# Attention, linear layer and two layer norms on one core: another order of query pairs, and changes to the first and last steps

## The diff under test

There are five parts. The second and third head group take the pairs in the order 0, 7, 1, 6, 2, 5, 3, 4 instead of 6, 0, 7, 1, 5, 2, 3, 4. At the start, the load of `w_kva` has a semaphore of its own: TensorE turns the twelve blocks of `w_qa` when that weight is there, then the four of `w_kva`, then the first token tile, and the tail of `w_kva` last. `project_key` of the third token tile of a chunk stands one fill later. The last tile of all is normalised by VectorE with mean and inverse deviation, in place of ScalarE with a scale and a shift, and GpSimd leaves out the two small operations that make the shift.

```diff
-        KEY_BEHIND = (2, 0, 2, 0)
+        KEY_BEHIND = (2, 0, 3, 0)
...
-            sp.dma_start(wa_rows[:, 3, :], w_kva[0:C]).then_inc(wa_loaded, 16)
+            sp.dma_start(wa_rows[:, 3, :], w_kva[0:C]).then_inc(kva_loaded, 16)
...
-            pe.wait_ge(ident_loaded, 16)
-            pe.wait_ge(wa_loaded, 32)
-
-            for k in range(KH):
-                for o in range(4):
-                    mm = pe.transpose(m.bank[4 + k][:, o * P:o * P + P], wa_rows[:, o, k * P:k * P + P], m.ident[:, :])
-                mm.then_inc(wa_turned, 1)
-            pe.wait_ge(tail_loaded, 16)
-            for k in range(KH):
-                mm = pe.transpose(TR[:, k * DR:k * DR + DR], wa_tail[0:DR, k * P:k * P + P],
-                                  m.ident[0:DR, 0:DR])
-            mm.then_inc(wa_turned, 1)
...
+            def turn_compress(o, k):
+                return pe.transpose(m.bank[4 + k][:, o * P:o * P + P], wa_rows[:, o, k * P:k * P + P], m.ident[:, :])
+
+            pe.wait_ge(ident_loaded, 16)
+            pe.wait_ge(wa_loaded, 16)
+            for k in range(KH):
+                for o in range(KR):
+                    turn_compress(o, k)
+            pe.wait_ge(kva_loaded, 16)
+            for k in range(KH):
+                turn_compress(KR, k).then_inc(wa_turned, 1)
+            turn_x(None, 0)
+            pe.wait_ge(tail_loaded, 16)
+            for k in range(KH):
+                mm = pe.transpose(TR[:, k * DR:k * DR + DR], wa_tail[0:DR, k * P:k * P + P],
+                                  m.ident[0:DR, 0:DR])
+            mm.then_inc(wa_turned, 1)
...
-            turn_x(None, 0)
             pe.wait_ge(wa_copied, KH)
...
-PAIR_ORDER = [[6, 0, 7, 1, 5, 2, 3, 4]] * 3 + [[4, 7, 3, 6, 2, 5, 1, 0]]
+PAIR_ORDER = [[6, 0, 7, 1, 5, 2, 3, 4]] + [[0, 7, 1, 6, 2, 5, 3, 4]] * 2 + [[4, 7, 3, 6, 2, 5, 1, 0]]
...
             def store_out(u):
-                sp.wait_ge(applied, u + 1)
+                if u < NT - 1:
+                    sp.wait_ge(applied, u + 1)
+                else:
+                    sp.wait_ge(applied_last, 1)
...
                 nc.gpsimd.tensor_tensor(inv_z[b], safe_z[b], half, ALU.pow).then_inc(z_inv, 1)
+                if u == NT - 1:
+                    return
                 pool.wait_ge(z_inv, u + 1)
...
+            def apply_last(u):
+                b = u % 4
+                dve.wait_ge(z_inv, u + 1)
+                nc.vector.tensor_scalar(z[b], z[b], mean_z[b][:, 0:1], inv_z[b], ALU.subtract, ALU.mult
+                                        ).then_inc(applied_last, 1)
```

More of the change, by code:

```diff
@@ L172, in prepare_phase @@
         wa_loaded = sem("wa_loaded")
+        kva_loaded = sem("kva_loaded")
         wa_turned = sem("wa_turned")
@@ L361, in _ @@
             load_x(0, 0)
-            pool.wait_ge(wa_loaded, 32)
+            pool.wait_ge(wa_loaded, 16)
+            pool.wait_ge(kva_loaded, 16)
             load_x(0, 1)
@@ L1237, in attention_phase @@
         applied = sem("applied")
+        applied_last = sem("applied_last")
         out_stored = [sem(f"out_stored{b}") for b in range(4)]
@@ L1679, in _ @@
             for what, *at in STEPS:
+                if what == "apply" and at[0] == NT - 1:
+                    continue
                 if what == "centre":
@@ L2050, in _ @@
                     z_statistics(*at)
+                elif what == "apply" and at[0] == NT - 1:
+                    apply_last(*at)
 def build(nc, x, w_qa, q_ln, w_qb, w_kva, kv_ln, w_kvb, w_o, ffn_w, ffn_scale, ffn_bias,
```

## What the kernel has to compute

```python
# x: (1, 2048, 512); H=16 heads, QLR=384, KVLR=128, DN=DV=128, DR=64
cq  = rms_norm(x @ w_qa.T, q_ln)                      # (2048, 384)
q   = (cq @ w_qb.T)  -> 16 heads of 128 + 64; rope on the 64
ckv = x @ w_kva.T                                      # (2048, 128 + 64)
k_pe = rope(ckv[..., 128:])                            # shared by all heads
kv  = (rms_norm(ckv[..., :128], kv_ln) @ w_kvb.T)      -> k_nope, v per head
scores = (q_nope @ k_nope.T + q_pe @ k_pe.T) * 192 ** -0.5, causal
out = softmax(scores) @ v, heads joined, @ w_o.T       # (2048, 512)
y = layernorm(x + out)
result = layernorm(y + y @ (weight * scale).T + bias)
```

## Where the time went without the edit

| what | us |
|---|---|
| time, median of 3 runs (1620.33 to 1621.62) | 1621.12 |
| profiled execution, its own time | 1623.73 |
| profiled execution, span of the core | 1622.0 |
| PE busy, DVE busy | 1583.1 (98%), 1453.1 (90%) |
| ACT busy, POOL busy | 1118.6 (69%), 995.3 (61%) |
| PE busy in 20 us from the start | 11.11 |
| PE busy in 22 us to the end | 14.06 |
| PE busy from 480 to 530 us (within the first two groups) | 50.00 |
| idle of PE from 480 to 1250 us that a release ended | 3.5 in all |
| load of `w_qa`: issued at 1.32, issue to landing | 4.9 |
| load of `w_kva`: issued at 1.79, issue to landing | 6.3 |

### Profiler output for the unedited kernel

One profiled execution on the slowest core, in us unless ns is written; L12 is line 12 of the kernel. 1 busy time (PEld: TensorE's weight loads), 2 busy tenths in 40 slices (PEclk: granted clock), 3 DMA queues, 4 the chain that ended last, 5 costly groups with the idle time before them and its releaser, 6 DMA issues.

```text
span 1622.0 us, 26880 instructions
## 1 busy us (share of the span) xinstructions
PE 1583.1 (98%) x8085; PEld 1339.7 (83%) x8085; DVE 1453.1 (90%) x2707; ACT 1118.6 (69%) x2082; POOL 995.3 (61%) x1001
## 2 busy tenths in 40 slices
PE   7999999999999999999999999999999999999887
PEld 6778888888888888888888888888888888888766
DVE  4666999998999999999999899999999999999996
ACT  5664676766667676766777676766767777776674
POOL 4333566666666666566666566665656766666796
PEclk9999999999999999999999999999999999999899
DMA  8994321222321412223212322123123112111332
GB/s 252 358 341 138 116 72 66 92 66 92 121 74 40 147 43 85 72 85 130 85 59 73 124 72 85 53 79 125 65 72 114 49 59 66 53 46 60 123 98 91
DMA packets 116441, 163.94 MB, mean 101 GB/s; under 512 B 13648, under 2 KB 88144, under 8 KB 114640
## 3 DMA queue, kind: packets, MB, share of 16 engines
q1 hardware_dynamic: 111440, 146.05, 27.3%
q0 software_dynamic: 4864, 16.26, 3.1%
HBM read 101.19 MB, written 61.08 MB: 100 GB/s over the span
## 4 chain that ended last, share of the span: by engine, by line
PE 88%; POOL 3%; DMA 3%; DVE 2%; issue 1%; ACT 1%; SPq 0%; DVEq 0%; POOLq 0%; ACTq 0%
PE rows L1507 24%; PE bank L1507 12%; PE rows L1549 8%; PE bank L1525 7%; PE bank L1528 7%; PE bank L1526 7%; PE rows L1470 4%; PE bank L1470 4%; PE rows L424 3%; PE bank L1549 3%; PE bank L1483 2%; PE rows L1483 2%; DMA wq<-wq_dram 2%; PE rows L1569 1%; POOL split_p L1740 1%
## 5 line engine op out<-in xcount | busy, mean ns | idle before, releaser
L1740 POOL TENSOR_TENSOR split_p<-pool,split_p 128x512 fp32r<-128x512 f32 x544 | 704.5, 1296 | 436.0 <-ACT split_p L1636 434.5
L1636 ACT CAST split_p<-pool 128x512 fp32r<-128x512 f32 x544 | 338.4, 622 | 111.4 <-PE bank L1528 81.6
L1919 DVE TRANSPOSE_TENSOR_REDUCE parts<-pool 128x16 f32<-128x512 f32 x544 | 377.2, 693 | 0.0
L1912 DVE TENSOR_TENSOR pool<-bank,pool 128x512 f32<-128x512 f32 x544 | 368.2, 677 | 2.2
L1629 ACT ACTIVATE pool<-pool 128x512 f32<-128x512 f32 x544 | 342.5, 630 | 19.3 <-DVE pool L1912 17.8
L1507 PE MATMUL rows<-q_c,key_c 128*128 128x512 f32 x1089 | 310.7, 393 | 0.0
L1624 ACT COPY pool<-rows 128x512 f32<-128x512 f32 x320 | 186.2, 582 | 91.6 <-PE rows L1507 91.6
L1507 PEld LDWEIGHTS rows<-q_c,key_c 128*128 128x128 f32 x1089 | 198.3, 188 | 36.3
L1507 PE MATMUL rows<-q_pe,key_pe 128*128 128x512 f32 x726 | 224.7, 391 | 1.3 <-DMA q_pe<-pe_dram 1.3
L1525 PE MATMUL bank<-split_p,val 128*128 128x512 f32 x544 | 218.5, 402 | 1.3 <-ACT o_sum L1642 1.3
L1528 PE MATMUL bank<-split_p,val 128*128 128x512 f32 x544 | 213.1, 392 | 3.7 <-POOL split_p L1740 3.7
(11 more groups left out here) (202 smaller groups left out, 2419.2 us busy)
## 6 DMA issues: line engine op xcount, KB each, us to landing
q_pe<-pe_dram SPq DMA_DIRECT2D x128, 128.0 KB, 2.6
y_dram<-y SPq DMA_DIRECT2D x62, 256.0 KB, 2.1
cq<-cq_dram SPq DMA_DIRECT2D x19, 768.0 KB, 4.8
y<-y_dram SPq DMA_DIRECT2D x48, 256.0 KB, 3.3
pe_dram<-by_sin SPq DMA_DIRECT2D x32, 256.0 KB, 2.2
pe_dram<-by_cos SPq DMA_DIRECT2D x32, 256.0 KB, 2.2
cq_more<-cq_dram SPq DMA_DIRECT2D x10, 768.0 KB, 5.0
table<-table_dram SPq DMA_DIRECT2D x56, 128.0 KB, 2.7
```

The source lines that it names most:

```text
L1636: nc.scalar.copy(split_p[:, n % 2, 0, :], slot(n)).then_inc(p_hi, 1)
L1740: nc.gpsimd.tensor_tensor(split_p[:, n % 2, 1, :], slot(n), stored(split_p[:, n % 2, 0, :]), ALU.subtract).then_inc(p_lo, 1)
L1912: nc.vector.tensor_tensor(slot(n), MAXES, slot(n), ALU.add).then_inc(shifted, 1)
L1919: nc.vector.tensor_reduce(parts[:, t, :], in_blocks(slot(n)), AX.X, ALU.add, apply_transpose=True).then_inc(summed, 1)
```

## A guess before measuring

TensorE was taken to bound the attention phase; 1621.1 + 13.4 (waits for `wo`) + 1 (clock) - 1.5 (start) - 0.7 (end) = 1633.3 us. Predicted 1633 us, 8 times in 10 between 1627 and 1639 us.

## Measured

Run time went up by 0.54%.

The changed kernel takes 1629.87 us in the median of 4 runs (1628.49 to 1631.84), against 1621.23 us (1620.33 to 1621.62) before: 8.6 us slower, ratio 1.0054 with a 95% interval of 1.0042 to 1.0065. The execution shown here took 1629.27 us, its span is 1627.6 us. The span is 5.6 us longer than that of the profiled execution before, which took 1623.73 us, 2.5 above the median of its kernel; the medians differ by 8.6.

A forecast was written before the change was run, and what follows sets the result against it.

The forecast's parts named there:

- the wait is lost in full: Attention phase: TensorE is busy without a gap from 480 to 530 us, so any wait in its fixed order costs fully.
- The size of one wait: Starts of second and third group: `wo` load 10.3 us less 3.6 us of work, 6.7 us each, 13.4 us in all.
- 1 us for the clock: Behind the waits for `wo`: a wait this long may cost some TensorE clock, 1 us added.
- has little to give back: Attention phase: new order keeps the same work, and only 3.5 us of released idle stood from 480 to 1250 us.
- 1.5 us off at the start: First steps: twelve of sixteen transposes can run from 6.2 us and the tail's 0.7 us leaves the path; 1.5 us saved.
- 0.7 us off at the end: Last tile: waiting for two small operations and ScalarE's 0.81 us shrinks to one VectorE pass; 0.7 us saved.
- The moved `project_key` as worth nothing measurable: `project_key`, moved one fill later: claimed to have no measurable effect on the time.
- The other outcome that was named: Group starts: `wo` lands before the first `y` is due, leaving about 1617 us; any faster result was given 0.08.

## Review

### Why the prediction was right, and where it was off

The prediction was 1633 us, slower by 12, for 1629.87 measured, slower by 8.6. Its direction and its cause held, and several of its terms did not. That the sum came as near as it did is in part luck: the waits were taken 4.9 us too long in all and the slow clock 2.9 us too short.

The main cause of the loss: TensorE waits at the starts of the second and third head group for the reload of the output weights `wo`, because the new order puts the work of only two key tiles, 4.4 us, between the issue of that reload and its first use, and the load needs 8.2 to 8.9 us. With the new order kept and the two reloads left out (both groups then use the first group's weights) the kernel took 1618.56 us instead of 1629.87, so the reload costs 11.3 us. The new order alone, put into the kernel before, took 1630.89 us against 1621.31. With pair 1 first (four key tiles, and one projection between) and the reload kept it took 1619.23 us: 9.1 us of work then stand between issue and first use. What counts is the distance from issue to use, not that a short pair leads.

Point by point:

- That the wait is lost in full, since TensorE is busy without a gap: it holds. The first output projection `y` of a group is late by 3.9 and 4.6 us, its matmuls run slow for another 1.7 and 2.2 us, and the four sum to 12.4 us. From the reload of `wq` in the first group to the last reload of `wo` the changed kernel needs 1250.5 - 398.8 = 851.7 us, the one before 1243.0 - 401.3 = 841.7: 10.0 more; the difference of 2.4 to the 12.4 is in the fourth point.
- The size of one wait, forecast as 10.3 us of load less two slots of 1.81 us (a slot is the work on one key tile), 6.7 us: mis-sized, it was 3.9 and 4.6. The larger part of the error is the 10.3 us. It was read as the median of the reloads, but the line of the profile holds three stores to DRAM as well, of 10.6 to 11.9 us; the reloads of the kernel before took 10.1, 8.9 and 9.0 us, and those the changed kernel waited for 8.2 and 8.9. The rest is the distance, which was 543.42 - 539.05 = 4.4 us and not 3.6, since the values of the slot in which the last `y` stands still follow it.
- 1 us for the clock: mis-sized, it was 1.7 + 2.2 = 3.9 us. The granted clock was 1.00 before each wait and 0.50 for most of the twelve matmuls behind it. The two errors partly cancel: 12.4 us for wait and clock, where 14.4 were forecast.
- That the order "has little to give back": missed, and it explains most of the rest. In the kernel before, the output projection waits twice for GpSimd's part of its input, 2.9 us in all between 480 and 1250 us; in the new order these waits are gone and 0.6 us of another is there. Between the reload of `wq` in the first group and the last one of `wo` the kernel with the new order and without the reloads needs 1240.4 - 400.8 = 839.6 us, the one with the old order and the same ends 1240.7 - 398.7 = 842.0: 2.4 less. So 12.4 - 2.4 = 10.0, which is the difference of the two traces above. In the times this gain is less plain: the medians of these two kernels are 1618.56 and 1619.35 us, and their ranges overlap, so its size rests on the traces. Behind that stretch the changed kernel was 1.9 us shorter (1627.6 - 1250.5 = 377.1 against 1622.0 - 1243.0 = 379.0), of which the end explains 0.8. The other 1.1 goes with the clock: TensorE has nearly the same waits there in both traces, but from about 140 to 60 us before the end the granted clock was 0.92 and 0.95 (two pieces of 40 us) in the kernel before and 0.96 and 0.96 in the changed one. Why it differed stays open.
- 1.5 us off at the start: not shown, and a wait was left out of the working. The transposes do begin 1.9 us sooner, but the block behind the first projection needs `w_qb`, whose load GpSimd issues after both first weights as before. In all four traces with the new start TensorE stood idle ahead of this block, for 0.3 to 2.7 us, and began it within 0.1 us of the landing of that load. It began at 17.1 us with the new start and the old order, and at 16.8 us with the old start and the new order. In the two traces of the changed kernel and the kernel before, which both had a slow first projection (4.70 and 4.45 us, against 3.0 in the others), it began at 17.3 and 18.9 us. Over six traces the first store of `wq` was issued between 28.5 and 31.3 us, the earliest with the old start.
- 0.7 us off at the end: it holds. From the start of the last inverse deviation to the issue of the last store it was 1618.34 - 1616.38 = 1.96 us, and is 1623.62 - 1622.46 = 1.16: 0.8 less.
- The moved `project_key` as worth nothing measurable: not tried alone. From the first to the last store of `wq` in the preparation phase it is 89.96 - 30.56 = 59.4 us before and 88.09 - 29.06 = 59.0 after, and 59.0 to 59.3 in the other three traces that have the moved step, so 0.4 us at most.
- The other outcome that was named, in which the load lands in time, was put at about 1617 us. Its own terms, both ends and the whole 3.5 us of idle, give 1621.1 - 1.5 - 0.7 - 3.5 = 1615.4 us; with the two reloads left out it was 1618.56.

With the old order, all parts but the order together gave 1619.35 against 1621.31 us, 2.0 us with an interval of 0.8 to 3.9. Of that 0.8 is the end; whether the start gives anything stays open.

### What to carry to other kernels

A single buffer that is reloaded at a boundary makes the length of the first unit behind the boundary a condition of the schedule: before reordering, set the load's time from issue to landing against the work between its last reader and its next one, counted step by step in the static order. Take that time from the reloads alone: a summary of a tile can mix its stores with its loads, and here that made 10.3 us out of 9.0. Where the first unit is too short, the next longer one can be enough, but look at what is to spare: here 9.1 us of work stood against loads of 8.1 to 10.1 us. For a wait in the middle of dense matmuls, reckon the slow clock behind it beside the wait itself: here it added 1.7 us to 3.9 and 2.2 us to 4.6.

### What the runs showed of the hardware that was not expected

- A wait of 3.9 us was enough to lose the clock, and the first time it was lost after the wait: granted 1.00 from 543 to 547 us, while the engine stood idle, and 0.50 from 549 to 551 us, while it worked. The second time, with 4.6 us of wait, it fell at 903 us, 2.1 us after the engine had stopped, and the twelve matmuls took 4.92 us instead of 4.41. The length of the idle time alone does not say whether the clock falls: ahead of the first block that needs `w_qb`, 2.2 us of idle were followed by a granted clock of 0.70 from 18 to 20 us (sixteen matmuls in 3.01 us) in one trace, and 2.7 us of idle by 1.00 (2.02 us) in another.
- A semaphore wait for a DMA need not be named as such: the 8.2 us stand as "issue" in the list of waits. Only the time of landing, and the run without the load, tie them to it.
- The first projection of the same code took 4.45 us in one execution and 3.02 in another, both at a granted clock of 1.00, and everything behind it shifted by 2.1 us. The cause stays open. Two traces that differ by 2 us after the first 20 us need not show an effect of the change.
- The same reload of 2 MB took between 8.1 and 10.1 us (16 reloads in six traces), and a store of 2 MB in the preparation phase 10.6 us or more. The 10.1 us came at the first boundary of the kernel before, beside six smaller loads; with the old order and the new ends the same six loads stood beside it and it took 8.8 us. So its neighbours alone do not explain the difference.
